# Attention and experts in one pipelined kernel: route weights, stores of running sums, a silu and the first tail batch's loads take other places

## What was changed

On VectorE, `route_weights(1)` goes from between two hidden tiles of the third iteration to behind `scan(2)`, ahead of that iteration; in `weigh_down`, `values_turned(n)` comes between the high and the low parts of the down weights; `reciprocal(14)` goes into iteration 15, and in the tail `numerator(14)` and `attended(14)` stand first. On SyncE, the store of the second batch's running sums goes ahead of `stacks(2, 0)`, and batch 14's sums and reciprocals are moved in iteration 15. On ScalarE, `silu(f, 4)` goes between the two squares of section 5, and in the tail `hidden_hi(b, 0)` changes places with `attended_hi(a)`.

```diff
@@ -335,7 +335,7 @@
                     stacks(i, 1)
                     if not one:
                         running_sums_out(i)
-                if experts:
+                if experts and not is_last(f):
                     sums_in(f)
                 sp.wait_ge(raw_ready, p * NG + NG)
                 sp.sem_inc(turns, 1)
@@ -346,9 +346,11 @@
                     sp.dma_start(xres[:, 0:D], w_down[:, TILES - 1]).then_inc(wd_in, 16)
                     sp.dma_start(xres[:, D:2 * D], w_o).then_inc(late_in, 16)
                 if experts:
-                    if isinstance(i, int) and i == NB:
+                    if is_last(f):
                         sums_in(NB - 1)
-                    reciprocal_round(f)
+                        reciprocal_round(NB - 1)
+                    else:
+                        reciprocal_round(f)
                     residual(f)
                 if experts and not is_last(f):
                     sp.wait_ge(hid_masked, f * (TILES - 1) + TILES - 1)
@@ -356,6 +358,10 @@
                     load_chosen(f + 1)
                     if isinstance(i, int) and i == NB - 1:
                         load_chosen(NB - 1)
+                        sums_in(LAST[0])
+                        reciprocal_round(LAST[0])
+                if one:
+                    running_sums_out(1)
                 if project:
                     stacks(n, 0)
                 if one:
@@ -363,10 +369,8 @@
                     load_chosen(0)
                     sp.wait_ge(xt_ready, NB)
                     sp.dma_start(wd_raw, w_down[:, 0:TILES - 1]).then_inc(wd_in, 16)
-                    running_sums_out(1)
                 if isinstance(i, int) and i == NB:
                     residual(NB - 1)
-                    reciprocal_round(NB - 1)
                 if experts:
                     result_out(f, PIECES)
                 if isinstance(i, int) and i == NB:
@@ -723,8 +727,9 @@
                     squares()
                     sums_out_of_psum(i, 0)
                 elif k == 5:
-                    squares()
+                    square(i, 2 * k)
                     silu(f, 4)
+                    square(i, 2 * k + 1)
                     if project:
                         qk_hi(n, 0)
                         qk_hi(n, 1)
@@ -758,8 +763,8 @@
                 silu(b, 0)
                 hidden_hi(a, 4)
                 silu(b, 1)
+                hidden_hi(b, 0)
                 attended_hi(a)
-                hidden_hi(b, 0)
                 silu(b, 2)
                 hidden_hi(b, 1)
                 silu(b, 3)
@@ -1019,12 +1024,13 @@
                 dve.wait_ge(wd_lo_ready, 1)
                 dve.wait_ge(wo_lo_ready, 1)
 
-            def weigh_down():
+            def weigh_down(n):
 
                 dve.wait_ge(wd_in, 16 * 2)
                 for t in range(TILES - 1):
                     nc.vector.tensor_scalar(wd_hi[:, t, :], wd_raw[:, t, :], wcol[:, t:t + 1], None,
                                             ALU.mult).then_inc(wd_hi_ready, 1)
+                values_turned(n)
                 for t in range(TILES - 1):
                     dve.wait_ge(wd_hi_ready, t + 2)
                     nc.vector.scalar_tensor_tensor(wd_lo[:, t, :], wd_raw[:, t, :], wcol[:, t:t + 1],
@@ -1119,6 +1125,7 @@
                 dve.wait_ge(qk_ps, 3 * 4)
                 split_x(3, xb_hi, xb_lo, xb_hi_ready, xb_ready)
                 scan(2)
+                route_weights(1)
 
             def iteration(i, attend, project):
                 f, n = i - LAG, i + 1
@@ -1134,8 +1141,6 @@
 
                 hidden(0)
                 hidden(1)
-                if first:
-                    route_weights(1)
                 reciprocal(f)
                 hidden(2)
                 hidden(3)
@@ -1145,12 +1150,13 @@
                     qk_lo(n, 1)
                     if first:
                         mean_weights()
-                        weigh_down()
+                        dve.wait_ge(cum_ready, n)
+                        weigh_down(n)
                 dve.wait_ge(up_ps, f * TILES + TILES)
                 split_x(f + 1, xa_hi, xa_lo, xa_hi_ready, xa_ready)
                 numerator(f)
                 attended(f)
-                if project:
+                if project and not first:
                     dve.wait_ge(cum_ready, n)
                     values_turned(n)
                 att_parts(f)
@@ -1158,11 +1164,13 @@
                     qk_lo(n, 2)
                     qk_lo(n, 3)
                     scan(n)
+                else:
+                    reciprocal(LAST[0])
                 result(f)
 
             def reciprocal(f):
                 landed(f, den_in, last_den_in)
-                if not isinstance(f, int) or f > 0:
+                if not (isinstance(f, int) and f in (0, NB - 1)):
                     dve.wait_ge(recip_out, f * 16)
                 at, to = (last_den, last_denr) if very_last(f) else (den[:], denr[:])
                 nc.vector.scalar_tensor_tensor(at, at, 2 * ATT_EPS, count[:], ALU.add,
@@ -1207,7 +1215,8 @@
             def last_experts():
 
                 a, b = LAST
-                reciprocal(a)
+                numerator(a)
+                attended(a)
                 product(a, 0)
                 product(a, 1)
                 parts(a, 0)
@@ -1219,18 +1228,16 @@
                 parts(a, 3)
                 reciprocal(b)
                 parts(a, 4)
-                numerator(a)
-                attended(a)
                 product(b, 0)
                 product(b, 1)
+                parts(b, 0)
                 att_parts(a)
-                parts(b, 0)
                 numerator(b)
                 parts(b, 1)
                 product(b, 2)
                 attended(b)
+                parts(b, 2)
                 product(b, 3)
-                parts(b, 2)
                 product(b, 4)
                 parts(b, 3)
                 att_parts(b)
```

## The computation

```python
xn = layernorm(x)
q, k, v = xn @ Wq, xn @ Wk, xn @ Wv                    # by head
phi(t) = [1, t / 16**0.25, (t outer t) / (sqrt(2) * 4)]
qk = tril(phi(q) @ phi(k).T)
denom = sum(phi(q) * cumsum(phi(k)))
att = (qk @ v) / (denom + 1e-9) @ Wo
topw, topi = top_k(sigmoid(xn @ gate_w.T + lb_bias), 2)
topw = topw / (topw.sum(-1) + 1e-8)
for e in range(8):                                     # sel: tokens that chose e
    y_e = silu(xn @ gate[e].T) * (xn @ up[e].T) @ down[e].T
    ffn += where(sel, y_e * mean(topw of e over its tokens), 0)
ffn += silu(xn @ shared_gate.T) * (xn @ shared_up.T) @ shared_down.T
out = x + att + ffn
```

## Where the time went without the edit

| | us |
|---|---|
| median of three runs | 595.02 |
| profiled execution, its own time | 592.52 |
| its span in the trace | 590.8 |
| TensorE (PE) busy | 557.8 (94%) |
| VectorE (DVE) busy | 436.4 (74%) |
| ScalarE (ACT) busy | 451.9 (76%) |
| GpSimd (POOL) busy | 270.7 (46%) |
| mean granted clock of TensorE | 0.984 |
| chain of waits: `cum` of batch 2 (L1099) starts | 93.78 |
| chain of waits: `route_weights(1)`, L980 to L992 | 100.45 to 104.25 |
| chain of waits: four `wd_lo` (L1030) end | 117.89 |
| DMA issues: `recip` of batch 14, then `last_recip` of batch 15 | 564.51, 572.51 |
| chain of waits: last matmuls end | 585.35 |

### Its profile

The page is one execution under the profiler, slowest core; times in us unless marked ns, Lnnn a source line. Parts: engine busy times, 40 slices in busy tenths (PEclk is TensorE's granted clock), DMA queues, the critical chain, the costliest instruction groups (busy, mean ns, idle before and its releaser), DMA issues.

```text
span 590.8 us, 14254 instructions
## 1 busy us (share of the span) xinstructions
PE 557.8 (94%) x4286; PEld 335.0 (57%) x4286; DVE 436.4 (74%) x801; ACT 451.9 (76%) x594; POOL 270.7 (46%) x483
## 2 busy tenths in 40 slices
PE   9778998789999999999999999999999999999994
PEld 4434455455556555565666555565655665555662
DVE  7996996857767676867777676867678676758386
ACT  6579998648787887878787877878786878778541
POOL 1223594325454554445454545444554545445440
PEclk9889999989999999999999999999999999999996
DMA  3972138616566574656566665656565666746442
GB/s 111 338 241 109 31 117 254 180 20 192 173 200 179 174 184 155 145 154 184 152 192 178 196 184 158 153 176 152 147 199 155 200 178 188 191 138 167 82 97 53
DMA packets 124054, 95.66 MB, mean 162 GB/s; under 512 B 78272, under 2 KB 88768, under 8 KB 123456
## 3 DMA queue, kind: packets, MB, share of 16 engines
q1 hardware_dynamic: 122976, 95.26, 56.6%
q10 hardware_dynamic: 1056, 0.13, 0.1%
HBM read 31.26 MB, written 13.76 MB: 76 GB/s over the span
## 4 chain that ended last, share of the span: by engine, by line
PE 62%; DVE 11%; issue 7%; ACT 7%; DMA 6%; SPq 5%; ACTq 0%; DVEq 0%
PE ps_av L1342 19%; PE ps_s L1314 12%; PE ps_x L1362 9%; PE ps_x L1294 7%; PE ps_x L1296 5%; PE ps_x L1295 5%; DMA sums<-raw_sums 3%; ACT wts L579 2%; DMA running_sums<-cum 2%; SPq L310 2%; PE ps_x L1373 2%; ACT sil L598 1%; PE ps_x L1384 1%; DVE qk_parts L895 1%; SPq L433 1%
## 5 line engine op out<-in xcount | busy, mean ns | idle before, releaser
L579 ACT ACTIVATE wts<-ps_s 128x1024 f32<-128x1024 f32 x320 | 311.2, 1033 | 53.4 <-PE ps_s L1314 53.4
L484 POOL TENSOR_SCALAR_AFFINE_SELECT wts<-wts 128x256 f32<-128x256 f32 x256 | 154.3, 625 | 151.5 <-ACT wts L579 151.5
L1342 PE MATMUL ps_av<-wts,v_padded 128*10 128x512 f32 (+3 forms) x2048 | 151.1, 436 | 0.8 <-ACT raw_sums L586 0.8
L1314 PE MATMUL ps_s<-q_stack,k_stack 64*128 64x512 f32 (+3 forms) x1024 | 124.3, 349 | 4.4 <-ACT wts L579 3.5
L1314 PEld LDWEIGHTS ps_s<-q_stack,k_stack 64*128 64x128 f32 x1024 | 79.4, 186 | 71.7 <-ACT wts L579 35.1
L480 POOL TENSOR_SCALAR_AFFINE_SELECT wts<-wts 128x256 f32<-128x256 f32 x128 | 53.2, 416 | 115.8 <-ACT wts L579 115.3
L1342 PEld LDWEIGHTS ps_av<-wts,v_padded 128*10 128x10 f32 x2048 | 50.6, 92 | 78.6 <-issue 68.8
L903 DVE TENSOR_TENSOR sil<-sil,chosen 128x512 f32<-128x512 f32 x56 | 46.6, 832 | 43.3 <-ACT sil L598 43.3
L916 DVE TENSOR_TENSOR sil<-ps_x,sil 128x512 f32<-128x512 f32 x70 | 48.4, 692 | 35.5 <-ACT sil L598 20.1
L586 ACT ACTIVATE raw_sums<-ps_av 128x512 f32<-128x512 f32 x64 | 38.3, 599 | 38.4 <-PE ps_av L1342 35.5
L1294 PE MATMUL ps_x<-xa_hi,w_hi 128*128 128x512 f32 x142 | 61.9, 436 | 2.5 <-DVE sil L916 2.5
(11 more groups left out here) (200 smaller groups left out, 715.9 us busy)
## 6 DMA issues: line engine op xcount, KB each, us to landing
q_stack<-qk_parts SPq DMA_DIRECT2D x96, 256.0 KB, 2.8
k_stack<-qk_parts SPq DMA_DIRECT2D x96, 256.0 KB, 3.0
chosen<-choices SPq DMA_DIRECT2D x30, 256.0 KB, 4.0
sums<-raw_sums SPq DMA_DIRECT2D x64, 72.0 KB
running_sums<-cum SPq DMA_DIRECT2D x16, 256.0 KB, 2.3
num<-sums SPq DMA_DIRECT2D x15, 256.0 KB, 3.7
att<-running_sums SPq DMA_DIRECT2D x15, 256.0 KB, 3.2
rec<-recip SPq DMA_DIRECT2D x15, 256.0 KB, 3.6
```

The costliest lines, as they stand in the source:

```text
L484: nc.gpsimd.affine_select(out=v, in_=v, pattern=[[0, 2], [1, P]], **keep).then_inc(masked, 1)
L579: nc.scalar.activation(wts[:, g % 2, j, :], ps_s[:, u % 2, :], ACT.Square, bias=1.0, scale=0.25).then_inc(squares_ready, 1)
L1314: last = nc.tensor.matmul(ps_s[:, u % 2, a * S + lo:a * S + lo + S - key * P], k_st[rows, 2 * g + k, key * P:(key + 1) * P], q_st[rows, 2 ...
L1342: last = nc.tensor.matmul(ps_av[32 * j:32 * j + VCOLS, key * P:S], vp[:, key, j * NG + g, :], w, start=(n == 0), stop=(n == 3))
```

## Forecast, written ahead of the run

TensorE was taken as nearly always at work in the loop, waiting in two stretches, the third iteration and the tail. 595.0 - 5.7 (third iteration) - 5.5 (tail) - 1 (loop) = 582.8 us, range 577.5 to 588.5.

## Timing with the edit

Change in run time: -2.7%.

The changed kernel takes 578.68 us (median of four runs, 578.04 to 579.24). Against the kernel before, 594.25 us over all its runs by then, the ratio is 0.9729, 95% interval [0.9682, 0.9776]: 15.6 us less. The profiled execution has a span of 576.3 us after 590.8.

A forecast was written before the change was run, and what follows sets the result against it.

The forecast's parts named there:

- TensorE's waits in the third iteration would go: Third iteration: TensorE's stops of 0.98, 1.54 and 1.15 us and about 2 of 3.59 us go; about 5.7 us.
- route_weights(1) in itself costs two stops, and the early store lets the first product come sooner: Third iteration: moving route_weights(1) removes 1.54 and 1.15 us; storing sums earlier lets scan(2) run before 93 us, removing 0.98.
- xv ahead of the low parts shortens the wait for the downs: Third iteration: the downs wait for wd_lo instead of xv, so about 2 of the 3.59 us go.
- the loop has room for 1 us only: Loop: silu ahead of the second square brings last product and projection forward; 1.4 us idle over ten iterations; 1 us.
- the tail brings 5.5 us: Tail: batch 15's products start about 4 us sooner, its reciprocal round trip near 567 us, TensorE idles less; about 5.5 us.
- The way to the other side: Loop: second square behind silu holds scores 0.5 us in 14 iterations (7 us), ending at 599 us; slower by over 1%: 0.02.

## Looking back

### Why the prediction was right, and where its terms were off

The forecast was 582.8 us, 577.5 to 588.5, made of 5.7 us in the third iteration, 5.5 in the tail and 1 in the loop. The kernel went from 594.25 to 578.68 us (ratio 0.9729, interval [0.9682, 0.9776]), inside the range near its lower end: 15.6 us less where 12.2 were forecast. That the sum came so near is in part luck: the loop brought 4 us more than its term and the tail about 4 us less by the times, and the two errors cancel.

**The main cause is the third iteration.** With its three moves undone (route_weights(1), the store of batch 1's running sums, and xv, the turned values) the changed kernel took 586.68 us, 8.0 more; from the first gate matmul of this iteration to that of the next it took 43.30 us before, 35.67 after, and 43.41 with the moves undone. Put back one at a time, the store, xv and the route weights cost 6.6, 4.1 and 1.5 us of this stretch; that is more than the 7.7 us of all three, so part of the gain is there only when the moves stand together. Next comes the place of the silu (583.65 us with it undone, 5.0 more), then the tail (580.23 us, 1.6 more). The three add up to 14.5 of the 15.6 us. The kernels with a part undone were timed in other sessions than the 578.68 us, where the kernel before took 593.0 to 593.4 us, so each price is uncertain by up to 2 us.

**That TensorE's waits in the third iteration would go: right, its term too small.** The forecast took away 0.98, 1.54 and 1.15 us and 2 of the 3.59 us ahead of the downs, the matmuls of the down projection. The trace has 0.18, nothing, nothing and 1.16 left, 5.9 us less. The forecast left out the clock. In the kernel before, TensorE stood idle for 3.59 us and then ran the downs at a granted clock of 0.50 (1.2 GHz), so that six of them with scores took 3.77 us; after the change it stands 1.16 us, the clock stays at 1.00 (2.4 GHz), and they take 2.29. That is 1.5 us more, 7.4 of the measured 7.6. The Trainium skill's page "TensorE: Matmul & The Clock Gate" (What's actually happening) describes a gate that leaves an idle TensorE at half of its clock and releases it under activity; the traces agree (0.50 against 1.00).

**That route_weights(1) in itself costs two stops, and the early store lets the first product come sooner: right in direction, but the two hang together.** With only the store put back, the kernel took 585.98 us in one run (7.3 more): VectorE's scan of the values waited 4.98 us for the store, route_weights(1) stood behind it, TensorE waited 4.76 us and went on at a clock of 0.54. With only route_weights(1) put back it took 580.71 us: the store is early, the two stops are 0.87 and 1.11 us, and the move is worth 1.5 us of the iteration where the forecast gave its stops 2.7. So without the store the moves of route_weights(1) and xv together gained 1.2 of the 7.7 us (42.23 us from gate to gate against 43.41 with all three undone). The early store opens a slot on VectorE: the scan ran at 89.94 us in place of 93.78. The route weights (nine operations, not ten) fill most of it, so that the first product starts only 0.8 us sooner behind the first gate (6.93 us in place of 7.73). What moving the route weights alone would do was not tried.

**That xv ahead of the low parts shortens the wait for the downs: right.** With only xv put back the kernel took 583.15 us (4.5 more), the wait was 3.75 us and the clock fell to 0.55 behind it. It was the costliest single wait of that iteration before, and putting it back costs 2.6 us of waiting and 1.5 of slow matmuls. After the change the downs wait 1.16 us, until the low parts of the down weights are there, as forecast.

**That the loop has room for 1 us only: this step missed.** The mechanism was right, as ScalarE's silu now comes ahead of a square of scores and TensorE's last projection no longer waits for it; the size was not. The forecast read "1.4 us idle over ten iterations" from the sum of busy time, 331.57 of 333 us. From a weighted sum to the same one of the next iteration it took 32.69 us and takes 32.27, 0.42 us less each time, and the twelve iterations of the loop with iteration 15 went from 423.93 to 419.50 us (12 x 0.42, less 0.63 in iteration 15). With the silu alone put back they took 424.07. The busy time hides the wait. With the silu put back, the held matmul starts 0.54 us after the one before it, where 0.23 is usual, and the next one 0.34 us later, while the gap between the end as drawn and the next start was 0.14. The Trainium skill's page "Perfetto Trace Analysis" (Tensor Engine Instruction) says that the end of a matmul in a profile is estimated and not observed; the trace agrees, as matmuls drawn 0.40 us long start 0.23 us apart. The chain of waits of the profile before had shown it: it left TensorE in that section of the loop and went through two squares and the silu. After the change it stays on TensorE.

**That the tail brings 5.5 us: direction right, size too large.** VectorE's products did come free of batch 14's reciprocals. But the reciprocal of batch 15 was done 12.4 us behind the tail's first gate instead of 13.2, only 0.8 us sooner, and TensorE's two waits for VectorE ahead of its last downs shrank from 1.78 and 1.54 us to 1.02 and 1.01 and did not go. From the first gate to the end of the span the tail went from 35.49 to 32.07 us (3.4). With all of the tail put back it took 34.65 us, against 32.03 to 32.86 us in six traces with the changed tail, and by the times the tail is worth 1.6 us. What held the rest no run isolated; the traces show two things. VectorE is busy without a break in those last microseconds, 3.80 of 4 us, and product after product sets TensorE's downs. And in the changed kernel's own trace, whose last matmuls ran at a granted clock of 1.00, batch 14's transpose and addition are still running on VectorE when the last matmul is done, so that batch 15's start later: the time behind the last matmul's start grew by 0.57 us. Two operations, the low part of batch 14's attention and the sum for batch 15, take 1.66 us each instead of 0.69 while GpSimd multiplies (559.66 to 562.65 us), but this is no new cost: the tail before has four of 1.64 to 1.70 us. The share that was forecast for the clock came in some traces only: in the 4 us from 22 us behind the tail's first gate it was 1.00 in one and 0.69 in another with the same tail.

**The way to the other side**, a second square that waits behind the silu and holds TensorE's next scores in every iteration, does not happen where projections follow: the loop became faster. In iteration 15, which has none, it does: TensorE waits 0.47 us for the square, and the step between two weighted sums grows from 5.32 to 5.95 us, once.

### What to carry to other kernels

Where TensorE looks fully busy, compare starts: the distance between the same instruction in successive iterations, and between neighbours against the usual 0.23 us, finds waits that the busy share swallows, and a chain of waits that leaves the bottleneck engine at the same place of every iteration points at such a wait. Price a wait with what the clock does behind it: here 3.59 us of waiting cost 1.5 us more. When an operation moves ahead on an in-order engine, ask what now stands in front of it; with the store that holds the scan left late, the route weights and xv together gained 1.2 us of that iteration, and all three moves 7.7.

### What the runs showed of the hardware

TensorE's clock fell behind single waits of 3.59, 3.75 and 4.76 us (granted clock 0.50, 0.55 and 0.54 in the stretches after them), and not behind one of 1.16 us. In the tail, one order of work with two waits of 1.02 us or so met either: in the 4 us from 22 us behind the tail's first gate it was 1.00 in one run and 0.69 in another, and the last matmul started 25.6 or 27.0 us behind the tail's first gate.

A VectorE operation with both inputs in SBUF took 1.66 us in place of 0.69 in some places where GpSimd multiplied two SBUF tiles. The Trainium skill's page "SBUF — State Buffer" (Who interferes with whom) says that these two kinds of operation contend for a port pair; the traces agree, and VectorE's products that take one input from PSUM kept their 0.69 us: the one at 550.85 us ran beside masks multiplied from 549.10 to 551.94 us. Not every overlap cost VectorE: an operation with both inputs in SBUF at 549.11 us kept 0.68 us, and there the two multiplications on GpSimd took 2.84 us together, where two others took 1.18 and 1.17.
